# New stage orders for TensorE, ScalarE and VectorE in the two-lane own part of an 8-core decoder kernel

### What is the reference?

```python
# layer 1, per sequence (T = 128, D = 128, H = 16, DK = DV = 64, chunks C = 64)
Q, K, V = (shortconv(x, w) @ W.T + b ...)          # Q, K divided by their norms
alpha   = sigmoid(silu(x @ Wad.T) @ Wau.T)         # decay of each channel
beta    = sigmoid(x @ Wbeta.T)
S = 0
for chunk:                                          # gated delta rule
    O = q @ S + tril(q . decay . (k*beta)) @ v
    for t: S = S*a_t;  S += (b_t*k_t) (v_t - k_t S)
x = layernorm(x + (rmsnorm(O) * gate) @ Wo.T)
x = layernorm(x + cross_attention(x, context))      # 16 heads
x = layernorm(x + spiking_ffn(x))                   # fc, 5 steps, proj
```

### Which lines change?

Three of the four digit strings are replaced. The numbers of zeros and ones stay the same, and so do GpSimd's string, the stage lists and `CFILL`, which goes by stage and sequence.

```diff
         CORDER = {
             "pool": (
                 "000000111111000000111111"
             ),
             "pe": (
-                "0100010110010000100001010010000100010000010000100101011010110101010001110010101010001111000101110101"
-                "0010011011010101010101001101001011000100010010011011001101101011011111111011011111011011101101100111"
-                "101111010011"
+                "0100101010010000100001010010001000010000010000101010101010111011001000110001101010001110100110110101"
+                "0010101101010011010101001101000101100100010011101010100101101011011111111001111011110111101010011111"
+                "111101010011"
             ),
             "act": (
-                "0100011010000010000100101010001100100010001000110011011010101010110101101000101000111000000001001111"
-                "00101100011010101010001001111001111101010111110111111110011101101011110110110011"
+                "0100101010000001000011010100000110001011000011001001011111100001010101100100101001011000000001101100"
+                "10101100011010010101001001111110110110100111111110111011100111011010111111010011"
             ),
             "dve": (
-                "0100100000110001001011100101000101000000101001011000010110101010010101001010010110100101100001010010"
-                "11001000011100010101011010101111011100100101010111101011011010110111111111101110110110110101"
+                "0101000000100011001101000101101000100001001101010010000110101010100101001010101010100111000010010010"
+                "11010000011010010100110101110111011101110010001011100111010101101111111111101011111011010101"
             ),
         }
```

### What did one profiled run look like?

One profiled execution on the slowest core, in us unless ns is written; L12 is line 12 of the kernel. 1 busy time (PEld: TensorE's weight loads), 2 busy tenths in 40 slices (PEclk: granted clock), 3 DMA queues, 4 the chain that ended last, 5 costly groups with the idle time before them and its releaser, 6 DMA issues. The chain is left out here.

```text
span 953.6 us, 24656 instructions; the slowest of 8 cores (948.6 to 953.6 us)
## 1 busy us (share of the span) xinstructions
PE 881.4 (92%) x10339; PEld 636.7 (67%) x10339; DVE 678.4 (71%) x1353; ACT 592.4 (62%) x1461; POOL 213.0 (22%) x458
## 2 busy tenths in 40 slices
PE   4999999999999999999999999999859999999877
PEld 3677577667767766676786777677515767667654
DVE  1797888779777877978777887787686355746525
ACT  3666766675686677577667756856656545646323
POOL 3302331341242134114213311411100212021300
PEclk9999999999999999999999999999979999999979
DMA  5600000000000000000000000000000000000000
GB/s 132 188 9 12 2 3 12 10 4 9 13 2 3 13 10 4 12 10 2 4 12 10 4 13 9 1 2 1 7 0 1 3 5 7 4 6 3 3 2 6
DMA packets 21583, 13.28 MB, mean 14 GB/s; under 512 B 9440, under 2 KB 19744, under 8 KB 21472
## 3 DMA queue, kind: packets, MB, share of 16 engines
q1 hardware_dynamic: 21472, 11.70, 4.7%
HBM read 11.43 MB, written 0.26 MB: 12 GB/s over the span
## 5 line engine op out<-in xcount | busy, mean ns | idle before, releaser
L455 DVE TENSOR_REDUCE m_front<-banks 128x4 f32<-128x512 f32 x256 | 175.0, 684 | 31.9 <-PE banks L386 22.6
L457 DVE TENSOR_TENSOR zels_front<-banks,m_front 128x512 f32<-128x512 f32 x256 | 177.0, 692 | 8.8
L435 ACT ACTIVATE PT_front<-banks 128x512 f32<-128x512 f32 x256 | 147.1, 593 | 49.3 <-PE banks L399 47.6
L399 PE MATMUL banks<-ident,zels_front 128*128 128x128 f32 x1024 | 154.7, 279 | 6.9 <-DVE zels_front L457 5.8
L399 PEld LDWEIGHTS banks<-ident,zels_front 128*128 128x128 f32 x1024 | 112.8, 141 | 60.8 <-DVE zels_front L457 37.3
L386 PE MATMUL banks<-Kbd_front,qT_front 32*128 32x512 f32 x512 | 129.5, 638 | 4.1 <-ACT PT_front L435 1.4
L620 ACT ACTIVATE rstd_front<-banks,eps 128x128 f32<-128x128 f32 x160 | 58.5, 366 | 49.0 <-PE banks L764 19.2
L1214 POOL TENSOR_TENSOR PT<-zels,unit 128x512 f32<-128x512 f32 x24 | 30.6, 1275 | 186.8 <-ACT zels L1577 167.1
L408 PE MATMUL banks<-PT_front,V_front 128*32 128x128 f32 x2048 | 71.1, 277 | 1.1 <-ACT PT_front L435 0.9
L448 DVE TENSOR_TENSOR Kbd_front<-banks,headmask 128x512 f32<-128x512 f32 x64 | 43.7, 688 | 31.1 <-PE banks L358 30.6
L408 PEld LDWEIGHTS banks<-PT_front,V_front 128*32 128x32 f32 x2048 | 50.4, 109 | 18.4 <-ACT PT_front L435 11.4
(11 more groups left out here) (311 smaller groups left out, 1816.4 us busy)
## 6 DMA issues: line engine op xcount, KB each, us to landing
x_front<-in_xT_dram SPq DMA_DIRECT2D x32, 64.0 KB, 2.6
ctxT_front<-in_ctxT_dram SPq DMA_DIRECT2D x32, 48.0 KB, 1.9
mask_u_front<-in_key_mask_dram SPq DMA_DIRECT2D x32, 16.0 KB, 3.3
x_all<-in_w_r_dram SPq DMA_DIRECT2D x2, 256.0 KB, 6.5
w_q<-in_w_q_dram SPq DMA_DIRECT2D x1, 512.0 KB, 4.5
w_k<-in_w_k_dram SPq DMA_DIRECT2D x1, 512.0 KB, 5.7
w_v<-in_w_v_dram SPq DMA_DIRECT2D x1, 512.0 KB, 5.7
w_o_t<-in_w_o_t_dram SPq DMA_DIRECT2D x1, 512.0 KB, 6.9
```

The costliest lines, as they stand in the source:

```text
L399: last = xp(n.bank[at % 2][:, j * P:(j + 1) * P], n.zels[:, at, j * P:(j + 1) * P], ident[:, :])
L435: act.activation(n.PT[:, unit_at(s, u), :], n.bank[u % 2][:, :], ACT.Exp, scale=-1.0).then_inc(ph.act[s], ph.AC.step(s, f"{t}PT{u}"))
L455: dve.tensor_reduce(top, scores, AX_X, ALU.min).then_inc(ph.dve[s], ph.DV.step(s, f"{t}max{u}"))
L457: dve.tensor_tensor(n.zels[:, u, :].rearrange("p (h k) -> p h k", h=HU), scores, top.unsqueeze(2).broadcast_to([P, HU, P]), ALU.subtract). ...
```

### What were the times without the change?

| | |
|---|---|
| time, median of 3 runs | 954.09 us (953.29, 954.09, 956.32) |
| span of the profiled execution, slowest core | 953.6 us (its own time is not among the records) |
| spans of the 8 cores | 948.6 to 953.6 us |
| mean granted TensorE clock of the cores | 0.985 to 0.991 |
| TensorE matmul busy | 881.4 us, 92% |
| VectorE busy | 678.4 us, 71% |
| ScalarE busy | 592.4 us, 62% |
| GpSimd busy | 213.0 us, 22% |

### What was predicted before the run?

TensorE was taken as nearly full, so only its idle time and the filling where a lane could go on could be won. 954.1 - 1 (steady stretch) - 1.5 (end) = 951.6 us, range 947 to 956.5 us.

### What happened to the run time?

Change in run time: -0.57%.

The changed kernel takes 0.9943 of the time before, with a 95% interval of 0.9926 to 0.9960: 948.5 us (948.50, 948.53 and 949.46) against 953.9 us, 5.4 us less. Three further executions of 987.7 to 1054.1 us, in which the cores of one die or both had a mean granted clock of 0.81 to 0.95, are left out; the kernel before has such executions too. The profiled execution took 949.46 us; the spans of its cores are 943.3 to 947.7 us against 948.6 to 953.6 us.

A forecast was written before the change was run, and what follows sets the result against it.

The forecast's parts named there:

- nothing changes ahead of the two-lane part: Ahead of the core's own part: nothing changes, so its 710 us stay.
- the end: 900 to 940 us, lane 1 solving, TensorE idle 7.6 us: the new order saves 1.5 us, clock as it was.
- lane 0's fc: At the end: fc no longer stands ahead of lane 1's yAT, lny and lnyv; 1 us saved.
- The division into 1 and 0.5 us: At the end: 1 us from fc, 0.5 us from the rest, including lane 0's yP1 and yP2 ahead of lane 1's X4.
- the bare gap of 1.97 us: In the chain at the end, 900 to 940 us: a gap counted as part of the larger opening for savings.
- the steady stretch at 1 us: Most of the own part: TensorE nearly full, idle 0.2 to 2 us per 20 us slice, so reshuffling saves 1 us.
- the clock as the way to a slower kernel: Thin stretch at the end: TensorE quiet longer, clock 0.80 not 0.875 over 40 us, costing about 3 us; 957 us; slower 0.21.
- A theory that fell on the way: Theory F, from the experiments: filling waits of the solves' W products gives at least half the gain, 2.7 us, about 0.997.

The follow-up runs named there:

- one exchange alone: Kernel before, with only TensorE issuing lane 1's Q ahead of lane 0's W1 and ScalarE copying lane 0's X1 ahead of four lane 1 copies; 955.75 us, single execution.

### Why the direction was right and the size less than half

**The main cause.** The new order saves 5.4 us (ratio 0.9943) because TensorE, which holds most of the chain of waits, stands less often behind a result of ScalarE, VectorE or GpSimd that the other lane's stage could have covered. The saving is spread over the whole two-lane part, the second layer for this core's own four sequences: with the new digits only in its first 95 us the kernel took 0.9982 of the time before, only in the next 82 us 0.9973, only in the last 60 us 0.9984, and the product of the three is 0.9939. The chain of waits says the same. Its first line before:

```profile
PE 18%; DVE 4%; ACT 3%; issue 1%; DVEq 0%; ACTq 0%
```

and after:

```profile
PE 21%; DVE 2%; issue 1%; ACT 1%; DVEq 0%; ACTq 0%
```

VectorE and ScalarE hold 3% of the span in the chain in place of 7%; over the eight cores it is 3 to 5% in place of 5 to 7%. No run changed the order of one engine alone, so how much each of the three new orders gives is open.

**Right: nothing changes ahead of the two-lane part.** Its first product came at 710.9 us on the mean core before and at 711.0 us after.

**Right in size, in part by luck: the end.** The forecast gave 1.5 us to the last stretch, 1 us of it to lane 0's fc, which no longer stands in front of lane 1. With only that stretch's order new the kernel took 1.5 us less (0.6 to 2.5 by the interval), and on a core at full clock the stretch went from 59.8 to 58.2 us. The idle time ahead of fc went from 0.7 to 0.0 us. The division into 1 and 0.5 us was not tested. The forecast also counted on the bare gap of 1.97 us in the chain, and that is no wait that an order could fill: it is a pause inside the 64 products of one stage, and the changed kernel has it with 1.51 us, and the pause in the stage ahead of it with 1.85 us in place of 0.88. Such pauses, counted from 0.13 us on, sum to 4.1 us in the last stretch before and 5.1 us after (mean of the six cores whose traces have every product). With only the last stretch's order new they sum to 5.0 us. So by this count the 1.5 us are what is left of a larger gain, after a loss of 0.9 us that the forecast did not have.

**Wrong: the steady stretch at 1 us.** This is the step that failed. TensorE was busy 19.84 of 20 us in a good slice and 18.05 in a poor one, and the forecast took its idle time as nearly all that an order could win. Measured, with the new order only up to lane 0's second round and only from there to lane 1's second solve, these parts bring 1.7 and 2.6 us by the times, and 1.7 and 1.9 us by the traces. Two things were misjudged. First, the idle time itself was read from two slices and not added up: on core 0 TensorE is idle 5.5 us in the first 95 us and 2.6 us in the next 82.5 us, and in the latter the new order cut it by 1.0 us. Second, another 0.9 us there came out of time that counted as busy: the same products took 79.9 us before and 79.0 us after, while their weight loads stayed at 56.2 us. From start to start of the products, the time at the changes between groups fell from 29.3 to 27.5 us and that inside groups only from 53.2 to 53.1 us. That fits waits ahead of a group that are hidden under the recorded end of the product before; which waits they were is not shown, and a part may be that other kinds of products now follow each other. The Trainium skill's page "Perfetto Trace Analysis", section "Identifying the Most-Contended Engine", says that the busy share of matmuls is a poor measure of how close TensorE is to its limit, because matmuls are pipelined, and to look instead at the useful arithmetic against the peak and at the share of weight loads. The trace agrees: weight loads filled 68% of the middle stretch where matmuls seemed to fill 97%, and the stretch still became shorter.

**Not borne out: the clock as the way to a slower kernel.** The feared case was a granted clock near 0.80 from 900 to 940 us; on the slowest core it was 0.91 and 0.91, after 0.85 and 0.90. The forecast had set it to "as it was". The last stretch of the slowest core was 64.4 us at 0.92 before and 61.3 us at 0.94 after, on cores at 0.99 to 1.00 it was 59.8 and 58.7 us. So part of what the slowest core gained probably goes with the clock. That does not carry the result: with the last stretch's order old and the first or the middle one new, the kernel was faster by 1.7 and 2.6 us.

**A theory that fell on the way.** The largest single change by line was in the products of the solve that wait for GpSimd (about 2.6 us less on one core), so the solves seemed to hold at least half of the gain. With the new order in the solves only the kernel took 0.9980 of the time before, with it everywhere else 0.9961: about a third lies in the solves, which have 16 of TensorE's 54 changed digits. Part of the 2.6 us was not waiting for GpSimd at all but pauses inside groups, which differ from core to core.

### What carries over to other kernels?

Where two streams share engines that issue in order, a busy share of 97% does not bound what a new order can win: add up the idle time of the whole stretch, and look at the time from the start of one product to the start of the next at the changes between groups, where a wait can hide in "busy" time. A gap inside a group of products that all wait for the same thing is no wait for another engine, and a new order does not fill it. Small waits are won in chains rather than one by one: one exchange alone gave 0.3 to 0.6 us of the 1.0 to 1.1 us that the full set gave at the same place, and in its trace a copy then came late for the next group. Cut both traces at the same event of the program, not at the same time; the middle stretch, at full clock, then took 82.5 us on all eight cores before and 80.6 to 81.1 us after, where whole executions differ by several us.

### What did the runs show of the hardware?

**Pauses at fixed places in TensorE's stream.** Inside groups of small products (64x64, f32), which otherwise start about 0.015 us apart, TensorE now and then starts nothing for 0.13 to 2.2 us. Counted from the first product of the two-lane part, on the six cores whose traces have all 4256 products, the long ones of the last stretch stand behind product 3589, 3716, 3843 and 3970, before and after the change alike. That is every 127 products. The pause at 3716 is in the products of line 1446 before and of line 1432 after. Pauses that only one of the two orders shows, at 1564 and 1691 before and at 1437 after, keep the same distance of 127 from one at 1310. And in the first solve, a group of 32 products has a pause behind its 18th on seven of the eight cores; with the other lane's products issued ahead of it, and so at a later place in the stream, it has none on any core. So it is the place in the stream of instructions that sets where they fall, and not the data or another engine; their length differs from core to core. Why is not shown; no run varied the number or the size of these products. They sum to 6.9 us of the two-lane part before and 7.8 us after, so they are not what the new order saves.

**The clock of single cores.** In one and the same execution before the change, the last stretch took from 59.6 to 64.4 us on the eight cores, which run the same instructions. The longest is the one with the lowest granted clock there, 0.92; the two cores at 1.00 took 59.6 and 59.8 us, and four cores at 0.94 took 61.4 to 63.1 us. A stretch of the same program without a low clock took 82.5 us on all eight. The spread of 5 us between cores is as large as the whole effect of the change.
